# One GpSimd operation for both groups of a pair in the fp4 feed-forward stage

## The edit

For each pair GpSimd issues one subtraction and one product over 1408 columns, where it issued two of each over 704. The count `h_quant` goes up by two, once, after the product. Groups that are rounded alone are treated as before.

```diff
             def hidden_rows(j):
                 first, n = F2_JOBS[j]
                 xn, ex, _, scales, _ = (t[0:T] for t in q_scratch_h[j % 2])
-                nb = I2 // QB
-                for i in range(n):
-                    at = slice(i * I2, (i + 1) * I2)
-                    rows_of(h_rounded, j, xn[:, at], ex[:, at], scales[:, i * nb:(i + 1) * nb],
-                            f2_h[:, (first + i) % F2_AHEAD, :]).then_inc(h_quant, 1)
+                to = first % F2_AHEAD
+                rows_of(h_rounded, j, xn[:, 0:n * I2], ex[:, 0:n * I2], scales[:, 0:n * I2 // QB],
+                        f2_h[:, to:to + n, :].rearrange("p g i -> p (g i)")).then_inc(h_quant, n)
```

## What the kernel has to compute

```python
def fp4_quant_dequant(x):            # _GRID = 0, .5, 1, 1.5, 2, 3, 4, 6
    xb = x.reshape(shape[:-1] + (shape[-1] // BLOCK, BLOCK))
    scale = jnp.max(jnp.abs(xb), axis=-1, keepdims=True) / 6.0
    scale = jnp.maximum(scale, jnp.float32(1e-12))
    xn = xb / scale
    idx = jnp.searchsorted(_MID, jnp.abs(xn))
    q = _GRID[idx] * jnp.sign(xn) * scale
    return q.reshape(shape)
...
gate = fp4_linear(x, w_gate)         # fp4_linear rounds both operands
y = fp4_linear(x, w_up)
h = jax.nn.silu(gate) * y            # 704 features
return fp4_linear(h, w_down)
```

## Where the time went without the edit

| | us |
|---|---|
| median of 3 runs (lowest, highest) | 1173.79 (1165.97, 1176.34) |
| profiled execution, its own time | 1164.87 |
| its span in the profile | 1163.1 |
| TensorE matmul busy | 1056.3 (91%) |
| VectorE busy | 812.6 (70%) |
| ScalarE busy | 475.3 (41%) |
| GpSimd busy | 201.3 (17%) |

### One profiled run, no edit

One profiled execution on the slowest core, in us unless ns is written; L12 is line 12 of the kernel. 1 busy time (PEld: TensorE's weight loads), 2 busy tenths in 40 slices (PEclk: granted clock), 3 DMA queues, 4 the chain that ended last, 5 costly groups with the idle time before them and its releaser, 6 DMA issues. The chain is left out here.

```text
span 1163.1 us, 22539 instructions
## 1 busy us (share of the span) xinstructions
PE 1056.3 (91%) x9478; PEld 868.3 (75%) x9478; DVE 812.6 (70%) x1526; ACT 475.3 (41%) x758; POOL 201.3 (17%) x169
## 2 busy tenths in 40 slices
PE   5799989989899999999999999979989897569997
PEld 4688866767656559879698786857757786469997
DVE  6877776868776654625558368997988877656774
ACT  3565554376222214304132142212227665336654
POOL 1101112300420110000000002344550102511111
PEclk7899999989999999999999999999997998779999
DMA  8760005000000000000000000100012000439992
GB/s 297 247 220 5 2 2 224 1 1 1 1 1 1 0 1 1 2 1 2 1 1 3 1 2 1 46 1 1 1 50 97 1 2 14 172 108 341 343 348 102
DMA packets 29078, 76.83 MB, mean 66 GB/s; under 512 B 5411, under 2 KB 22116, under 8 KB 23346
## 3 DMA queue, kind: packets, MB, share of 16 engines
q1 hardware_dynamic: 26274, 72.32, 17.1%
q0 software_dynamic: 2704, 3.06, 0.8%
HBM read 57.93 MB, written 18.40 MB: 66 GB/s over the span
## 5 line engine op out<-in xcount | busy, mean ns | idle before, releaser
L771 POOL TENSOR_TENSOR var_eps<-moments,c_eps 92x4 f32<-92x4 f32 x27 | 7.1, 263 | 545.8 <-DVE mean L1976 545.7
L1434 PE MATMUL ps<-work,w2a 128*128 128x368 f32 x256 | 80.3, 473 | 3.6 <-issue 3.6
L1434 PEld LDWEIGHTS ps<-work,w2a 128*128 128x128 f32 x256 | 48.3, 190 | 33.6 <-issue 4.2
L937 PE MATMUL ps<-xT_rounded,w2a_rounded 128*128 128x368 f32 x256 | 63.8, 339 | 1.1 <-DVE xT_low L2014 1.0
L1040 PE MATMUL ps<-ident,work 92*92 92x92 f32 x512 | 51.5, 254 | 10.9 <-ACT work L1626 5.7
L1626 ACT ACTIVATE work<-work 92x736 f32<-92x736 f32 x64 | 52.3, 819 | 22.1 <-DVE work L2165 21.6
L1659 ACT COPY work<-ps 92x736 f32<-92x736 f32 x64 | 47.0, 770 | 31.6 <-PE ps L1040 31.0
L1040 PEld LDWEIGHTS ps<-ident,work 92*92 92x92 f32 x512 | 44.3, 130 | 19.8 <-issue 10.8
L1985 DVE TENSOR_TENSOR h<-h,ps 92x1024 f32<-92x1024 f32 x19 | 23.1, 1215 | 49.1 <-PE ps L1446 24.2
L1475 PE MATMUL ps<-wf,work 128*92 128x256 f32 x192 | 47.0, 386 | 7.0 <-DVE h L2588 5.4
L1275 PE MATMUL ps<-xT,wf 128*128 128x368 f32 x144 | 50.8, 495 | 0.0
(11 more groups left out here) (358 smaller groups left out, 2771.6 us busy)
## 6 DMA issues: line engine op xcount, KB each, us to landing
w2a<-in_W SPq DMA_DIRECT2D x18, 1024.0 KB, 7.7
sorted_x<-zrow SPq DMA_DIRECT2D x108, 130.0 KB, 2.6
w<-in_W SPq DMA_DIRECT2D x10, 1024.0 KB, 6.9
wf<-in_W SPq DMA_DIRECT2D x10, 1024.0 KB, 7.8
w2a<-in_w2a SPq DMA_DIRECT2D x1, 4096.0 KB, 12.0
w2a<-in_w SPq DMA_DIRECT2D x2, 1280.0 KB, 5.3
work<-sorted_x SPq DMA_DIRECT2D x19, 130.0 KB, 6.0
wf<-in_wf SPq DMA_DIRECT2D x1, 2316.5 KB
```

Of the source, the lines that this page charges most:

```text
L937: last = pe.matmul(out_, lhs(a, kb).bitcast(F32R), rhs(b, kb).bitcast(F32R), start=(n == 0 and kb == 0), stop=(n == 2 and kb == KB - 1))
L1434: last = pe.matmul(pb[:, m, 0:CH], wt[:, j, m * P:(m + 1) * P], a2_uv[:, b, j, :], start=(b == 0 and j == 0), stop=(b == 1 and j == 7))
```

## Measured

New time over old: 1.0047, so close to no change.

Over 20 runs of each, the changed kernel took 1174.89 us in the median (1173.36 to 1179.61) and the kernel before 1172.76 (1164.89 to 1176.34). The ratio is 1.0047, with a 95% interval of 1.0031 to 1.0063: about 5.5 us slower (0.0047 x 1172.76), between 3.6 and 7.4. The medians themselves differ by less, 2.13 us: the runs of the kernel before are spread over 11.5 us, so the size of the loss is read from the stage in the traces, further down.

The account below looks back on a forecast made before the run. TensorE and VectorE were taken to carry the fp4 feed-forward stage together. About 4 us of waits and 1 us net of VectorE delay at each of two pairs, partly overlapping or absorbed, left +2.5 us: 1176 us, between 1168 and 1184.

Parts of the forecast that it names:

- the sum behind the forecast: fp4 feed-forward stage: TensorE's waits plus VectorE's delays, less overlap and idle gaps, leave +2.5 us.
- What GpSimd takes at 1408 columns: GpSimd's subtraction and product per pair: 3.28 and 2.6 us, 5.95 with the step between, against 6.32 before.
- The wait of TensorE at group 2: First pair: first group comes 2.8 us later, TensorE had 1.2 us of room, so it waits about 1.6 us.
- The later waits: TensorE at the later pairs' first groups: 0 to 0.8 us each, about 4 us in all if nothing absorbs it.
- The hold of VectorE: VectorE's normalisations wait for longer GpSimd instructions: 1 us net at each of the first two pairs, nothing clear later.
- The step that failed: Whole stage: both delays overlap in part and idle gaps of TensorE and VectorE absorb some, leaving +2.5 us.
- The slowest case named: Every first group waited for in full, nothing absorbed: six times 3.1 us, about 1192 us; slower by over 1%, chance 0.06.

## Afterwards

### Why the prediction came out in direction and was too small in size

It forecast 1176 us, within 1%, with a range of 1168 to 1184; 1174.89 was measured. The time fits, but part of that is luck: more runs put the kernel before at 1172.76 instead of 1173.79. The increase was forecast as about 2.5 us. The medians differ by 2.13, but the ratio, with its interval, gives 5.5 (3.6 to 7.4), and the stage itself grew by 6.4 and 7.8 us in two traces. So the near match of the medians is no support for the sum behind the forecast.

**The main cause.** The change made the stage longer in two ways: VectorE was held up by GpSimd's longer instructions, and TensorE got the first group of each pair only with the second. GpSimd gained 0.4 us per pair, which shortened nothing, as it was busy under half of the stage. The losses, with each part of the change run alone: merging only the first two pairs lengthened the stage by 4.1 us, merging only the last four by 2.25. In the first two pairs VectorE is the engine that sets the pace, and it was held (its instruction did not end) while the longer GpSimd instructions ran: two small normalisations took 5.89 us instead of 3.14, which made the next pair 1.2 us and the one after 2.5 us late; with four short operations and only the signal late, that third pair was 0.13 us late. By the fourth pair some 1.5 us more were lost, where TensorE ran a down product at the lower clock in 4.6 us for 2.96. The hold is not needed for that loss: with only the signal late it came too. In the last four pairs TensorE sets the pace and waited for first groups, 1.57 us at group 8 and 0.45 at group 10; the 0.29 us left of the 2.25 (less a gain of 0.12 ahead of them) was VectorE, held once more beside the last pair.

**What GpSimd takes at 1408 columns** was put at 3.28 and 2.6 us, from what it took at 704 and 512; it took 3.19 and 2.58. Right, though the two sizes of the subtraction (1.71 and 1.27 us) give a fixed part of 0.10 us and 3.32 us at 1408, not 0.13 and 3.28.

**The wait of TensorE at group 2**, forecast as 1.6 us, was 1.53. But it did not belong in the sum. TensorE had to wait for VectorE soon after in any case, 2.57 us before the change and 2.19 after it, and with the signal alone made late, 1.98 us of wait at group 2 moved the next pair by 0.06 us. The wait in the kernel before, then in the changed one:

```profile
761.62 0.89 PE L937 MATMUL ps<-work_rounded,xT_rounded 128*92 128x352 f32 x2 [2.57 <-DVE work L2514]
```

```profile
764.91 0.56 PE L935 MATMUL ps<-work_rounded,xT_rounded 128*92 128x352 f32 x2 [2.19 <-DVE work L2512]
```

**The later waits**, put at 0 to 0.8 us each, were 0 at groups 4 and 6 and 0.45 and 0.48 at groups 10 and 12, but 1.57 at group 8, a miss. There the long product took 3.67 us instead of 2.58, beside operations of VectorE. Timeline of the changed kernel:

```profile
816.67 3.67 POOL L787 TENSOR_TENSOR work<-work,w0o 92x1408 f32<-92x1408 f32 x1
816.98 0.91 DVE L2503 TENSOR_TENSOR xT_low<-w,xT_rounded 128x736 fp32r<-128x736 f32 x1
...
819.45 0.95 DVE L2420 TENSOR_SCALAR w0o<-w0o 92x88 f32<-92x88 f32 x1
...
820.39 0.69 PE L1459 MATMUL ps<-ident,work 92*128 92x92 f32 x6 [1.57 <-POOL work L787]
```

Before, GpSimd's second subtraction of the pair was the one beside that work, and took 3.00 us instead of 1.7, behind the first group's signal, so it cost TensorE nothing. With one signal for both, any stretch of the pair falls on the first group.

**The hold of VectorE**, forecast as 1 us net at each of the first two pairs and nothing clear later, was 1.22 to 1.23 and 1.25 to 1.30; later it was 0.29 us at the last pair. This was the best step. The Trainium skill, in "SBUF — State Buffer" under "Who interferes with whom", says that an instruction of VectorE in a mode that uses both of its port pairs contends with GpSimd for the pair they share: whoever issues first has that pair for its whole instruction, and the other is blocked. The durations agree, though no run shows which mode was used: the first normalisation ended 0.15 us after the subtraction, the second 0.15 us after the product. The same section names operations of VectorE with two SBUF inputs as well; the normalisation in the scalar-tensor-tensor form, which has two, took 6.03 us for two instead of 5.89, so it was held too.

**The step that failed is the last**: about 4 us of waits and 2 us of hold were counted, and 3.5 us of them taken off because "Both delays overlap in part, and idle gaps of the two engines absorb some". The counted terms were near: the waits came to 4.03 us in all, the hold to 2.5 at the first two pairs and 0.3 at the last. But only 2.0 us were absorbed, the waits at groups 2 and 12; the other 2.0 us of waits and the 2.8 of hold fell on the engine that set the pace at that place and stayed. That leaves 4.8 us, not 2.5. And one term was missing, TensorE's clock: 1.4 to 1.5 us in both traces of the changed kernel, and 1.45 more in one of them. With it the terms come to about 6.3 and 7.7 us, and the stage grew by 6.4 and 7.8. (The slowest case named, six waits of 3.1 us, also took more than the 2.8 us by which the first group was expected later; with 2.8 it ends at about 1191 us.) The granted clock by slices of 5 us of the changed kernel, where it was below 1.00 within the stage:

```profile
770.00:775.00 5.00, 5.00 (x18) 3.09 (x18) 4.93 (x6) 0.00 (x0) 0.09 (x1) 0.66 0.01 3
...
790.00:795.00 5.00, 4.19 (x12) 2.62 (x12) 4.74 (x6) 0.00 (x0) 0.07 (x1) 0.66 0.00 0
...
820.00:825.00 5.00, 4.61 (x22) 4.34 (x23) 3.33 (x5) 1.30 (x4) 0.33 (x1) 0.66 0.00 0
```

The kernel before had one such slice, 760 to 765 us, where TensorE had room. A value of 0.66 is a mean of time at 2.4 and at 1.2 GHz. Each of the three came after TensorE had stood still for 1.57 to 2.9 us. The one at 770 us came in both traces of the change and cost nothing that the pair starts show, as VectorE set the pace there. The one at 790 us cost the pair after it about 1.4 us and came in both traces too. The one at 821 us came in one and not in the other and is the difference of 1.45 us between them.

**Open:** why the clock falls after one idle stretch and not after another. In the kernel before TensorE waited 2.89 us ahead of group 4's down product, as it did after, and kept its clock:

```profile
786.22 2.96 PE L1475 MATMUL ps<-wf,work 128*92 128x256 f32 x12 [2.89 <-DVE h L2588]
```

The stretch there goes with the change in all traces taken: the product took 4.40 to 4.65 us in the five in which the first two pairs had only one signal, and 2.96 in the three in which they had two. But in two of those three the clock had been low a little earlier and TensorE waited only 0.49 and 1.38 us there, so one trace alone shows the same wait without the fall, and how the one signal would lead to it is not shown. Without that stretch the first two pairs cost 2.5 us rather than 4.1.

### What to carry to other kernels

Before joining two operations of an engine that is not the bottleneck, ask who uses the first half's result and when, and which engine the longer instruction keeps out; a saved fixed cost of 0.1 to 0.2 us is small beside either. Charge a delay to the engine that sets the pace at that place: in full if it falls there, not at all if it falls on the other. If the number of instructions is to go down, merge a step that nobody waits for and keep the last step in halves, each with its signal: the long subtraction with two products cost 1.3 us in the stage, where the full merge cost 6.4 to 7.8. How much of that is the signal and how much the shorter products was not tried apart.

### What the runs showed of the hardware that was not expected

- Some VectorE operations, these normalisations among them, ended only when a GpSimd instruction did, one at a time: with four instructions of 704 columns two normalisations took 3.14 us, with one subtraction of 1408 and two products 4.63, with two instructions of 1408 columns 5.89. Even a 92x32 operation of 0.18 us took 0.82 and 1.05 us when it met one. Not all are held: a reciprocal of 92x32 took 0.35 us beside GpSimd's product.
- GpSimd was slowed too: its 1408-column product took 3.67 us instead of 2.58 beside VectorE's work in the fourth pair (groups 8 and 9), and 3.66 or 3.67 in all four traces in which that pair is merged. Which operation of VectorE did it was not tried apart.
- A stretch of lower granted clock turned matmul pairs of 0.48 us into 0.79, and it cost the stage about 1.5 us only where TensorE set the pace.
